# Closing the first tile's mean earlier in VectorE's program order

## What was changed

VectorE's last steps for the first tile, which are the wait for the loop counts and for the cleared `mean`, `add_extra(0)` and the signal `mean_made`, are written ahead of the nine `low(v)` and `sort_later(2)` in its program. `user_low(0)` stays behind them. No instruction is added or dropped.

```diff
--- before.py
+++ after.py
@@ -621,14 +621,13 @@
             low_bias = slice(QUAD, 2 * QUAD)
             dve.tensor_tensor(bias_parts[low_bias, :], bias_raw[low_bias, :], bias_parts[low_bias, :].bitcast(F32), ALU.subtract
                               ).then_inc(bias_rounded, 1)
-            for v in range(RING):
-                low(v)
-            sort_later(2)
-
             dve.wait_ge(loops_ready, 1)
             dve.wait_ge(mean_cleared, 1)
             add_extra(0)
             dve.sem_inc(mean_made, 1)
+            for v in range(RING):
+                low(v)
+            sort_later(2)
             user_low(0)
```

## The program it belongs to

```python
def rec(sequence_ids, emb_table, proj_w, proj_b):
    # ids (512, 200) int32 below 109962, table (12500, 512), proj_w (512, 12500), proj_b (12500,), all f32
    valid = sequence_ids < emb_table.shape[0]
    safe_ids = jnp.where(valid, sequence_ids, 0)
    seq_emb = emb_table[safe_ids] * valid[..., None]
    denom = jnp.maximum(valid.sum(axis=1, keepdims=True), 1.0)
    user_repr = seq_emb.sum(axis=1) / denom
    return user_repr @ proj_w + proj_b          # (512, 12500)
```

## Baseline

| what | before |
|---|---|
| time, median of 3 runs | 380.33 us |
| the profiled execution: its time, its span | 378.66 us, 376.9 us |
| mean granted TensorE clock | 0.968 |
| busy: TensorE, VectorE, ScalarE, GpSimd | 325.4, 228.4, 196.2, 148.7 us |
| chain that ended last, by engine | PE 44%, DVE 20%, DMA 19% |
| gathers: issues, median from issue to landing | 140, 6.1 us |
| start of one gather to the next, 48.8 to 58.1 us | 1.3 us |
| last ~120 us of the span | TensorE busy 0.9 or more in every slice |

### Its profile

The page is one execution under the profiler, slowest core; times in us unless marked ns, Lnnn a source line. Parts: engine busy times, 40 slices in busy tenths (PEclk is TensorE's granted clock), DMA queues, the critical chain, the costliest instruction groups (busy, mean ns, idle before and its releaser), DMA issues.

```text
span 376.9 us, 4630 instructions
## 1 busy us (share of the span) xinstructions
PE 325.4 (86%) x1504; PEld 268.5 (71%) x1504; DVE 228.4 (61%) x403; ACT 196.2 (52%) x248; POOL 148.7 (39%) x144
## 2 busy tenths in 40 slices
PE   0898819999878199949979986999999999999996
PEld 0777718888556188838868865878888888888885
DVE  8998673708999896139985518970037775453000
ACT  1645700235666134258734237854378887887431
POOL 4777777762655637705677772200000000000000
PEclk9999978999999789998999996999999999999999
DMA  8999646999999849996699999475999999984222
GB/s 282 383 387 384 218 123 190 338 388 393 394 388 319 262 115 328 393 393 210 179 366 334 396 388 365 129 224 165 352 395 393 393 362 363 347 283 161 90 99 92
DMA packets 58149, 110.81 MB, mean 294 GB/s; under 512 B 8030, under 2 KB 51728, under 8 KB 58124
## 3 DMA queue, kind: packets, MB, share of 16 engines
q1 hardware_dynamic: 39292, 73.22, 52.9%
q0 software_dynamic: 11200, 23.71, 19.1%
q10 hardware_dynamic: 7632, 13.57, 11.3%
HBM read 97.88 MB, written 25.60 MB: 328 GB/s over the span
## 4 chain that ended last, share of the span: by engine, by line
PE 44%; DVE 20%; DMA 19%; SPq 6%; issue 5%; ACT 3%; DVEq 1%; ACTq 0%
PE out_ps L336 14%; PE out_ps L338 14%; DMA logits_dram<-late 14%; PE out_ps L343 14%; DVE w_lo L503 10%; DVE acc L563 8%; SPq L212 6%; DMA w_raw<-weight_dram 5%; ACT w_hi L366 2%; PE user_ps L310 1%; ACT late L379 1%; PE user_ps L318 1%; DVE keys L466 1%; DVEq L204 1%; DVE mean L569 1%
## 5 line engine op out<-in xcount | busy, mean ns | idle before, releaser
L247 POOL DMA_INDIRECT rows<-table_dram,pick x140 | 148.4, 1060 | 89.6 <-DVE acc L563 47.6
L503 DVE TENSOR_TENSOR w_lo<-w_raw,w_hi 128x500 fp32r<-128x500 f32 x184 | 124.5, 678 | 85.3 <-ACT w_hi L366 79.9
L336 PE MATMUL out_ps<-w_hi,user_hi 128*128 128x500 f32 x400 | 158.4, 396 | 10.1 <-DVE w_lo L503 9.6
L338 PE MATMUL out_ps<-w_lo,user_hi 128*128 128x500 f32 x400 | 157.3, 393 | 0.0
L379 ACT ACTIVATE late<-out_ps 128x500 f32<-128x500 f32 x100 | 58.3, 583 | 117.6 <-PE out_ps L343 68.4
L343 PE MATMUL out_ps<-w_hi,user_lo 128*128 128x500 f32 x400 | 106.9, 389 | 0.0
L336 PEld LDWEIGHTS out_ps<-w_hi,user_hi 128*128 128x128 f32 x400 | 76.7, 192 | 26.6 <-DVE w_lo L503 10.5
L366 ACT ACTIVATE w_hi<-w_raw 128x2000 fp32r<-128x2000 f32 x46 | 85.9, 1867 | 16.7 <-DMA w_raw<-weight_dram 12.1
L338 PEld LDWEIGHTS out_ps<-w_lo,user_hi 128*128 128x128 f32 x400 | 76.7, 192 | 15.2
L343 PEld LDWEIGHTS out_ps<-w_hi,user_lo 128*128 128x128 f32 x400 | 75.8, 190 | 15.4
L563 DVE SCALAR_TENSOR_TENSOR acc<-rows,weight,acc 128x512 f32<-128x512 f32 x99 | 69.4, 750 | 15.3 <-DMA rows<-table_dram,pick 15.1
(11 more groups left out here) (44 smaller groups left out, 48.6 us busy)
## 6 DMA issues: line engine op xcount, KB each, us to landing
w_raw<-weight_dram SPq DMA_DIRECT2D x46, 1000.0 KB, 13.0
logits_dram<-late SPq DMA_DIRECT2D x100, 250.0 KB, 6.5
late<-bias_dram ACTq DMA_DIRECT2D x53, 250.0 KB, 6.0
rows<-table_dram,pick POOLq DMA_INDIRECT x140, 6.1
late<-ids_dram SPq DMA_DIRECT2D x1, 300.0 KB, 3.1
late<-ids_dram SPq DMA_DIRECT2D x1, 100.0 KB, 2.1
late<-bias_dram SPq DMA_DIRECT2D x2, 48.8 KB
```

Source lines behind the costliest of these rows:

```text
L247: pool.indirect_dma_start(rows[:, n % ROW_RING, :], None, table_dram, bass.IndirectOffsetOnAxis(pick[:, q, k:k + 1].bitcast(U32), 0), boun ...
L336: pe.matmul(out_ps[b], user_hi[:, q, k, :], w_hi[:, j, k, :], start=False, stop=False, skip_group_check=n in seeds)
L338: pe.matmul(out_ps[b], user_hi[:, q, k, :], w_lo[:, j, k, :], start=False, stop=False, skip_group_check=n in seeds)
L503: ins = dve.tensor_tensor(w_lo[:, j, k, :], w_raw[:, j, k, :], w_hi[:, j, k, :].bitcast(F32), ALU.subtract)
```

## On the chip

Change in run time: -1.3%.

The changed kernel takes 375.38 us (median of 4 runs, 373.57 to 376.28) against 380.51 us (median of 4, 378.87 to 381.36) on the same chip: a ratio of 0.9869, 95% interval 0.984 to 0.9899. (The ratios in this document are not quotients of the medians beside them, and differ from these by up to 0.4%.) The profiled execution took 374.92 us, with a span of 373.1 us and a mean granted clock of 0.959.

The account below looks back on a forecast made before the run. Where the change acts, a handshake was taken to bound the kernel, not an engine's work. 380.3 us less 7.5 won at user_lo, plus 0.7 for gathers closer to the loads, gives 373.5 us, range 371.0 to 377.0.

Parts of the forecast that it names:

- The main cause: TensorE, ahead of the first tile's row 28: idles 7.81 us for a signal behind the third tile's sort; moving it ends this.
- Where `user_lo` starts: VectorE, behind the third tile's sort: user_lo starts at about 55.3 us instead of 62.78, 7.5 us won.
- The two groups of matmuls behind the stop: TensorE from 47.7 us: mean and last four rows take 2.1 and 4.6 us, ending at 54.4 us.
- the waits for `w_hi`: VectorE's w_lo: short waits (0.78 us before the last) take up the first w_lo's delay of about 1 us.
- How much stays: DMA after user_lo: gathers keep GpSimd's pace and come closer to the loads, which takes off about 0.5 to 1 us.
- free bandwidth from 55 to 63 us: DMA engines there: only 191 GB/s moved, so loads and stores that start earlier find room.
- this lead would carry on: From the second tile's sums on VectorE: the earlier start carries to its mean, then to the last, TensorE-bound part.
- The way to a slower kernel: Loads and stores hit gathers, VectorE's w_lo and row-sum train starts later: about 383 us; chance of slower 0.03.

## Review

### Why the prediction was right, and where its terms were off

**The main cause.** It was forecast that the time falls to 373.5 us (371.0 to 377.0), because TensorE stops ahead of the first tile's row 28 for a signal that VectorE gives only after its nine weight remainders (`w_lo`) and the third tile's sort. It fell from 380.51 to 375.38 us, and this is the reason. TensorE idled 7.81 us there before and not at all after. With VectorE's old order, and TensorE neither waiting for the mean nor adding it, the kernel took 375.65 us, a gain that can't be told from that of the change. With the signal between remainders and sort the stop was 2.53 us, the kernel took 376.3 us, and `user_lo`, the second of the two parts of the user sums that every projection needs, started at 57.69 us, between 55.31 us (changed) and 62.78 us (before).

**Where `user_lo` starts.** It was forecast at 55.3 us, just behind the first part, `user_hi`, with the sort done shortly before. It was found at 55.31 us, but that it fits so closely is luck: two errors offset each other. The two groups of matmuls behind the stop were carried over at their old lengths, 2.1 and 4.6 us; they took 1.06 and 3.74 us. They had been slow because the granted clock fell during the stop and stood at 0.50 (1.2 GHz) from 55.5 to 58.7 us; after, it is 1.00 (2.4 GHz). This fits the Trainium skill, "TensorE: Matmul & The Clock Gate", section "Part 1: The HAM clock gate", where the default state is the throttled one and activity releases it. So ScalarE began `user_hi` at 52.95 us and was done at 53.55, not at 55.0 to 55.5, and the sort came last. That in turn ended 0.9 us later than before, since VectorE's last four `w_lo` began at 47.85 instead of 46.95 us. The moved steps did delay the first `w_lo`, by 0.61 us (21.94 against 21.33 us), and the waits for `w_hi` can take that up, as was forecast: with the new order, and the second tile's gathers moving next to nothing, the last four began at 47.00 us. That run and the changed kernel differ long before any of those gathers: the `w_hi` that began at 23.55 us in the one, on a load's landing, began at 24.87 in the other. So the 0.9 us are not the order alone; why the load landed later stays open.

**The lead was counted at the wrong event.** `user_lo` starts 7.47 us earlier, but ScalarE's copy of the first projection's result 8.54 us, since the products with `user_hi` (8 matmuls, from 53.60 us) now run while VectorE ends its sort; before, both parts came one after the other behind the stop. The forecast left out these 1.07 us.

**How much stays: the failed term.** The forecast took off 0.7 us (0.5 to 1) because the gathers keep GpSimd's pace and so come closer to the loads. The direction was right and the size wrong: the loss was 3.46 us. From the first to the seventh copy it takes 24.56 us where it took 21.10. Projections, loads and stores start 8.5 us earlier, the gathers do not, and so more of the gathers' bytes fall between the stores for which the copies wait: 4.04 MB from first to seventh copy instead of 2.87 MB.

That the gathers' bytes are what costs the lead was shown by a pair of kernels in which the second tile's gathers move next to nothing. There the stretch is 17.64 us under the old order and 17.63 us under the new, the lead of 9.39 us arrives whole at the second tile's mean, and the new order is worth 9.83 us (377.58 to 367.75 us) instead of 5.13. How the bytes make 3.46 us is an estimate. In the first 21.1 us after the first copy the gathers move 0.77 MB more than before (3.64 against 2.87 MB), which at the 393 GB/s that the engines moved from 72 to 87 us is 2.0 us. All 1.17 MB more make 3.0 us, but part of them are a result, since a longer stretch lets in more gathers.

The forecast had looked for free bandwidth from 55 to 63 us only. That was real (191 GB/s) and was used (256 GB/s after), and so was that from 63 to 72 us (263 GB/s before, 397 after). But from 72 to 87 us the engines already moved 393 GB/s before, as they do after, so that what comes earlier finds no room there. The loads and stores issued from first to seventh copy took 14.8 and 14.5 us in the median from issue to landing, against 12.2 before, and 7.6 and 7.8 us under the new order with the second tile's gathers moving next to nothing. By the Trainium skill, "DMA: Bandwidth & Descriptors", section "Queues, rings and completion order", each DMA engine takes turns between the queues it has work for. The trace agrees in so far as the gathers' queue had 44.3% of the engines' time in that stretch where it had 37.0% before; it doesn't show the turns.

**From there to the end.** From the first copy's 8.54 us the 3.46 us and another 0.34 us behind the seventh copy go off, and 4.74 us are left at the second tile's mean. That this lead would carry on was right: 4.74 us there, 4.76 us at the fourth tile's, 3.8 us between the spans of the two profiled executions, 5.13 us between the medians. The last differences are no more than single executions differ by (the four spans of the changed kernel lie between 371.8 and 374.5 us). So the forecast of 6.8 us in all was too high by 1.7 us: it left out 1.07 us of lead and took the loss too small by 2.8. The measured time lies in the range in part because these two offset each other. (In the kernel before, TensorE is busy 0.9 or more in each of the last fifteen of 40 slices but the very last, which shows 0.6.)

**The way to a slower kernel.** It was named as loads and stores colliding with gathers, late copies and a late start of VectorE's long run of `w_lo` and row sums, at about 383 us, a price that no row was given for. The collision was real and took 3.46 us, but it took only part of the lead: the seventh copy still came 5.08 us earlier than before.

### What to carry to other kernels

Give a signal that another engine waits for as soon as what it stands for is done, even if the work it stands for is empty; a queue of unrelated work ahead of it costs the waiting engine its time and, for TensorE, its clock as well (here 2.0 us on top of a stop of 7.81 us). Count the lead at the first event that several later ones share, and then ask which stream doesn't move with it: what keeps its own pace puts more bytes in the way of what comes earlier. Where DMA is full behind the change, divide those bytes by its full rate before you forecast how much of the lead stays; here that gives 2.0 us for a window of the old length, of a loss of 3.46, so take it as a lower estimate.

### What I had not expected of the hardware

The clock also fell after short waits. In the kernel where TensorE doesn't wait for the mean, it ran without a gap from 39.4 to 51.2 us, then idled 0.46 us for `user_hi` and, 8 matmuls on, 2.26 us for `user_lo`. Its second projection then ran slow. TensorE's timeline there, and two stretches of that kernel:
```profile
57.48 0.54 PE L333 MATMUL out_ps<-w_hi,user_hi 128*128 128x500 f32 x1
57.82 0.62 PE L335 MATMUL out_ps<-w_lo,user_hi 128*128 128x500 f32 x1
...
61.97 0.39 PE L333 MATMUL out_ps<-w_hi,user_hi 128*128 128x500 f32 x1
```
```profile
53.00:57.60 4.60, 2.34 (x11) 1.66 (x10) 3.46 (x11) 0.14 (x1) 3.69 (x4) 1.00 0.70 192
57.60:60.80 3.20, 3.20 (x10) 2.50 (x9) 2.54 (x4) 0.44 (x1) 2.29 (x4) 0.50 0.79 248
```
The granted clock fell to 0.50 after the wait, with TensorE at work again: 0.62 us a matmul instead of 0.39, and the second copy came 4.49 us after the first (57.46 and 61.95 us) where 2.93 us is usual: 1.6 us for a wait of 2.26. In the changed kernel, where TensorE waited 0.46 us for `user_hi` and 0.37 us for `user_lo`, the first copies are 2.93 us apart from the start. Reaching a meeting point early gained nothing there. It was the same after the stop of 2.53 us, in the kernel with the signal between remainders and sort: the last four rows' 32 matmuls took 5.10 us instead of 3.74, with a granted clock of 0.74 in the mean from 50.5 to 57.0 us.
